# Moving three groups of ScalarE instructions among the T_inv and X copies of a gated delta-rule kernel

## The chip, the cores and the metric

The kernel runs on one core of one Trainium2 chip. The metric is the device time of one execution in microseconds; a profile of one execution gives the rows below. Engines are named as in the profile: PE is TensorE (PEld its weight loads), DVE VectorE, ACT ScalarE, POOL GpSimd, SP SyncE.

## The reference

A layer norm, an attention layer with a gated delta rule (4 sequences of 1024 tokens, 16 heads of 128), a residual, a layer norm, and a mixture of two of six experts with gelu, with a residual. The change touches the attention only:

```python
q = _short_conv(hidden_states @ Wq, conv_q).reshape(B, T, H, DK)      # conv of 4 taps, then silu
k = _short_conv(hidden_states @ Wk, conv_k).reshape(B, T, H, DK)
v = _short_conv(hidden_states @ Wv, conv_v).reshape(B, T, H, DV)
q = _l2norm(q) * SCALE
k = _l2norm(k)
...
def step(S, inp):
    qt, kt, vt, gt, bt = inp
    S = S * jnp.exp(gt)[..., None]
    err = jnp.einsum('bhk,bhkv->bhv', kt, S)
    delta = bt[..., None] * (vt - err)
    S = S + kt[..., None] * delta[:, :, None, :]
    ot = jnp.einsum('bhk,bhkv->bhv', qt, S)
    return (S, ot)
...
gate = (hidden_states @ Wg + bg).reshape(B, T, H, DV)
y = o * jax.nn.silu(gate)
y = y * jax.lax.rsqrt(jnp.mean(y * y, -1, keepdims=True) + EPS) * norm_w
```

## The kernel before, in words

The kernel has three parts: a first one (layer norm, transposes, decays), the attention's loop, and the mixture. The loop goes over units. A unit is one head and one chunk of 128 tokens of all 4 sequences, so there are 16 x 8 = 128 units, and one tile is 128 partitions by 512 columns (4 sequences by 128). Instead of stepping through tokens, a unit solves a triangular system: a matrix inverse is built by doubling block sizes in levels 1 to 6.

The work is a software pipeline written out by hand. In each step of `walk` (line 610 on) different stages belong to different units: z (n+1) is projected, a (n) is convolved and normalised, m (n-1) has its pair products built level by level, b (n-2) has its inverse built and first solution taken, c (n-3) is refined and makes output and state, e (n-4) is stored. Each engine has its own list of calls for a step, in a fixed order, and waits on semaphores; an engine never takes a later call before an earlier one. So a call that waits holds up all calls behind it on its engine.

The calls that matter, and their lines:

- The inverse of unit b at level l passes through three engines. TensorE's `inverse_z(l)` (line 762) multiplies with T_inv, and waits for `t_ready` of level l-1. VectorE's `add_identity_to_z(l)` (line 1090) makes ZI out of it. TensorE's `inverse_xt(l)` (lines 780 and 785) waits for ZI and for X, and gives the next T and X in PSUM. ScalarE's `take_t(l)` (line 1319) and `take_x(l)` (line 1328) copy them to SBUF.
- TensorE has other work between these, in the order `output()`, `project(3, (3,))` (the gate's projection, line 720), `inverse_z(4)`, `next_state()`, `level(3)` (line 739), `inverse_xt(4)`, `project(0, (0,))`, `inverse_z(5)`, `project(0, (1,))`, `level(4)`, `inverse_xt(5)`, `project(0, (2,))`, `inverse_z(6)`, `right_side()` (lines 816 and 820), `level(5)`, `inverse_xt(6)`.
- ScalarE's `square_output()` (line 1349) squares the gated output yg of unit c, which VectorE's `gated_output()` (line 1115) makes. `silu_gate()` (lines 1286 and 1289) carries over one column of the gate and applies silu to the next gate, out of the projection's PSUM bank. `silu_squares(w)` (lines 1263 and 1266) waits for the last tap of the convolution of the queries (w = 0) or the keys (w = 1), applies silu, and squares the result; GpSimd's `squares_left` goes on from there, and TensorE's `sums` sums the squares.
- VectorE's order around it is `add_identity_to_z(4)`, `convolve(1, (1,))`, `gated_output()`, `scale(3)`, `keep_pairs(3)`, `add_identity_to_z(5)`, `convolve(1, (2, 3))` (line 1025), `next_state()` (line 1127), `last_query()` (line 998, in the last unit of a head), `halo` (lines 986 and 988), `scale(4)` (line 1040), `keep_pairs(4)`, `add_identity_to_z(6)`.

Of the kernel before, what the change touches and what calls it, by code (L numbers as in the profile page):

```python
# [103 lines left out]
def attention(nc, ctx, env):  # L104
# [464 lines left out]
    def wait(eng, sig, unit, k):  # L569
        eng.wait_ge(sig.sem, sig.at(unit, k))  # L570
# [34 lines left out]
    def all_first_sides(tile, l):  # L605

        return sides(tile, l, 0, COUPLES, 0, COUPLES * P >> (l + 1))
# [10 lines left out]
    def by_batch(ap):  # L618
        return ap.rearrange("p (b t) -> p b t", b=B)
# [605 lines left out]
    def _(act):  # L1225
        def step(s):
# [30 lines left out]
            def silu_squares(w):  # L1257
                if a is None:
                    return
                wait(act, qk_conv_steps, a, (w + 1) * (TAPS - 1))  # L1260
                if w == 0 and m is not None:
                    wait(act, unit_ready, m, 1)
                nc.scalar.activation(silu[:, w], conv[:, w].rearrange("p b t -> p (b t)"),  # L1263
                                     ACT.Silu).then_inc(silu_ready.sem, 1)
                wait(act, silu_ready, a, w + 1)
                nc.scalar.activation(squares[:, w], silu[:, w], ACT.Square).then_inc(squares_ready.sem, 1)
# [10 lines left out]
            def silu_gate():  # L1277

                if b is None:
                    return  # L1280
                if c is None:
                    nc.scalar.activation(gate[:, :, 0], ident[:, 0:B], ACT.Copy, scale=0.0).then_inc(gate_carried.sem, 1)
                else:
                    wait(act, yg_ready, c, 1)
                    wait(act, gate_ready, c, 1)
                    nc.scalar.activation(gate[:, :, 0], gate[:, :, P], ACT.Copy).then_inc(gate_carried.sem, 1)
                wait(act, gate_carried, b, 1)
                wait(act, gate_projected, b, 1)
                nc.scalar.activation(gate[:, :, 1:1 + P], by_batch(bank[1][:]), ACT.Silu,
                                     bias=bg_col[s.par_b][:, 0:1]).then_inc(gate_ready.sem, 1)  # L1290

            def tail_squares():
                act.wait_ge(tail_steps, H * TAPS)
                nc.scalar.activation(tail_q[:], tail_conv[:], ACT.Silu).then_inc(tail_q_steps, 1)
                act.wait_ge(tail_q_steps, 1)
                nc.scalar.activation(tail_sq[:], tail_q[:], ACT.Square).then_inc(tail_q_steps, 1)
# [18 lines left out]
            def take_t(l):  # L1315
                if b is None:
                    return
                wait(act, t_done, b, l + 1)
                nc.scalar.activation(all_first_sides(T_inv, l),  # L1319
                                     bank[5][:, 0:UC // 2].rearrange("p (turned m s) -> p turned m s", turned=2, s=1 << l),  # L1320
                                     ACT.Copy).then_inc(t_ready.sem, 1)

            def take_x(l):

                if b is None:
                    return
                wait(act, x_done, b, l)
                nc.scalar.activation(all_second_sides(X[b % 2], l),  # L1328
                                     bank[2][:, 0:UC // 2].rearrange("p (turned m s) -> p turned m s", turned=2, s=1 << l),
                                     ACT.Copy).then_inc(x_ready.sem, 1)  # L1330

            def take_right_side():
                if b is None:
                    return
                wait(act, u_done, b, 1)
                nc.scalar.activation(U_r[:], bank[7][:], ACT.Copy).then_inc(u_ready.sem, 1)
                nc.scalar.activation(U_sb[:], bank[7][:], ACT.Copy).then_inc(u_kept.sem, 1)
# [7 lines left out]
            def square_output():  # L1345
                if c is None:
                    return
                wait(act, yg_ready, c, 1)
                nc.scalar.activation(y_sq[:], yg[:], ACT.Square).then_inc(y_sq_ready.sem, 1)
# [57 lines left out]
            silu_squares(0)  # L1407
            if m == LAST_UNIT:
                tail_squares()
            take_t(4)  # L1410
            take_x(4)
            square_output()
            silu_gate()
            take_t(5)
            take_x(5)
            silu_squares(1)
            take_right_side()
            take_x(6)
            take_projection(0)
# [12 lines left out]
            first_tap(1)  # L1432

        walk(act, step)
        act.wait_ge(tail_yg_ready, 1)
        nc.scalar.activation(tail_y_sq[:], tail_yg[:], ACT.Square).then_inc(tail_y_sq_ready, 1)
# [477 lines left out]
```

## Time and profile before

| what | value |
|---|---|
| time, median of 3 runs | 5606.85 us (5605.89 to 5609.65) |
| the profiled execution's own time | 5605.89 us |
| its span, first to last instruction | 5604.1 us |
| mean granted TensorE clock | 0.984 |
| PE busy | 5387.1 us (96%) |
| DVE busy | 4337.5 us (77%) |
| ACT busy | 3052.0 us (54%) |
| POOL busy | 1744.4 us (31%) |
| costliest group, line 720 (projections) | 2126.6 us |

Busy time is the sum of the durations of an engine's instructions. Matmuls are pipelined, so a matmul's duration is longer than the distance to the next one; the starts of the weight loads tell more closely when TensorE goes on. A bracket at the end of a row in order of time gives the idle time of the engine before the instruction and what ended it.

### The profile page before, as it was taken

What the parts mean: (1) busy time and instruction counts of PE and PEld (TensorE: products, weight loads), DVE (VectorE), ACT (ScalarE), POOL (GpSimd) and SP (SyncE); (2) the same over time, 40 slices, a digit from 0 to 9 for tenths busy, and PEclk for the clock granted to TensorE, in tenths of its full rate; (3) what the DMA queues carried; (4) which work ended last, traced back from release to release, by engine and by line L of the source; (5) the groups of instructions that cost most, each with busy time, mean ns of one, the idle gap of its engine ahead of it and who ended that gap; (6) DMA issues with size and microseconds to landing.
All of it is one profiled execution on the core that took longest, in us unless ns stands there. A gap on an engine that the chain in (4) does not pass through costs nothing. (4 is left out here: it accounts for less than half of the span.)

```text
span 5604.1 us, 86704 instructions
## 1 busy us (share of the span) xinstructions
PE 5387.1 (96%) x28996; PEld 3783.1 (68%) x28996; DVE 4337.5 (77%) x8413; ACT 3052.0 (54%) x5964; POOL 1744.4 (31%) x1767
## 2 busy tenths in 40 slices
PE   5599999999999999999999999999999999899999
PEld 2277777777777777777777777777777777344444
DVE  6699999899999999999989898999999997121110
ACT  3366666666666666666666666666666665000110
POOL 2233333333333333333333333333333332000000
PEclk8799999999999999999999999999999999899999
DMA  2111111111111111111111111111111110331221
GB/s 79 47 30 38 31 38 32 37 31 38 31 38 31 38 31 37 32 37 32 37 32 37 32 37 32 37 31 38 31 39 31 31 31 22 116 106 55 71 77 51
DMA packets 192033, 235.65 MB, mean 42 GB/s; under 512 B 41576, under 2 KB 136424, under 8 KB 187504
## 3 DMA queue, kind: packets, MB, share of 16 engines
q1 hardware_dynamic: 111016, 188.22, 11.4%
q10 hardware_dynamic: 80584, 41.95, 2.6%
q8 instruction: 236, 3.87, 0.3%
q14 instruction: 197, 1.61, 0.1%
HBM read 183.75 MB, written 46.38 MB: 41 GB/s over the span
## 5 line engine op out<-in xcount | busy, mean ns | idle before, releaser
L720 PE MATMUL bank<-xT,weights 128*128 128x512 f32 x4096 | 2126.6, 606 | 33.4 <-PEq L155 33.4
L1465 POOL TENSOR_TENSOR KR<-KR,decay_u 128x256 f32<-128x256 f32 x768 | 672.0, 875 | 1435.7 <-PE bank L739 1435.7
L739 PEld LDWEIGHTS bank<-KQ,KR 128*128 128x128 f32 x7168 | 913.9, 191 | 282.9 <-issue 238.2
L739 PE MATMUL bank<-KQ,KR 128*128 128x128 f32 x7168 | 960.9, 276 | 29.9 <-DVE KQ L1040 28.7
L1025 DVE SCALAR_TENSOR_TENSOR conv<-pre,taps,conv 128x512 f32<-128x512 f32 x1152 | 960.2, 834 | 17.8 <-ACT conv L1254 8.1
L1040 DVE TENSOR_TENSOR KQ<-KQ,decay_u 128x512 f32<-128x512 f32 x896 | 783.6, 875 | 194.4 <-PE bank L739 193.4
L1055 DVE COPY_PREDICATED all_pairs<-level_mask,bank 128x512 f32<-128x512 int32 x896 | 794.7, 887 | 0.0
L720 PEld LDWEIGHTS bank<-xT,weights 128*128 128x128 f32 x4096 | 663.1, 192 | 186.0 <-issue 164.2
L1319 ACT ACTIVATE T_inv<-bank 128x256 fp32r<-128x256 f32 x640 | 250.6, 392 | 696.8 <-PE bank L780 693.1
L762 PE MATMUL bank<-T_inv,pairs 128*128 128x128 f32 x1536 | 569.3, 455 | 3.4 <-ACT T_inv L1319 3.2
L762 PEld LDWEIGHTS bank<-T_inv,pairs 128*128 128x128 f32 x1536 | 291.4, 190 | 369.3 <-issue 297.7
L1664 PE MATMUL bank<-wo,y_in 128*128 128x512 f32 x1024 | 446.6, 595 | 23.6 <-DMA wo<-in_L_attn_Wo 22.4
L1459 POOL TENSOR_TENSOR KR<-KR,decay_u 128x128 f32<-128x128 f32 x128 | 118.4, 925 | 1123.8 <-PE bank L739 1123.8
L1238 ACT ACTIVATE pre<-bank 128x512 f32<-128x512 f32 x384 | 226.5, 590 | 384.5 <-DVE y_rn L1140 256.0
L780 PE MATMUL bank<-ZI,X 128*128 128x64 f32 x2560 | 425.1, 292 | 1.2 <-DVE ZI L1090 1.1
L1090 DVE TENSOR_TENSOR ZI<-bank,ident_each 128x256 fp32r<-128x256 f32 x768 | 318.6, 415 | 116.8 <-PE bank L762 116.6
L780 PEld LDWEIGHTS bank<-ZI,X 128*128 128x128 f32 x2560 | 346.7, 191 | 64.8 <-DVE ZI L1090 45.2
L1477 POOL TENSOR_TENSOR squares_rest<-conv,squares 128x512 fp32r<-128x512 f32 x256 | 364.1, 1422 | 71.1 <-POOL conv L1473 67.5
L1664 PEld LDWEIGHTS bank<-wo,y_in 128*128 128x128 f32 x1024 | 193.0, 191 | 257.0 <-issue 255.3
L1473 POOL TENSOR_TENSOR conv<-silu 128x512 f32<-128x512 f32 x256 | 333.5, 1303 | 17.6 <-ACT silu L1263 17.6
L785 PE MATMUL bank<-X,ZI 128*128 128x128 f32 x1536 | 329.2, 298 | 5.6 <-DVE ZI L1090 5.4
L1328 ACT ACTIVATE X<-bank 128x256 fp32r<-128x256 f32 x768 | 294.6, 384 | 56.4 <-PE bank L785 47.2
(190 smaller groups left out, 8838.3 us busy)
## 6 DMA issues: line engine op xcount, KB each, us to landing
decay_u<-decay_scratch SPq DMA_DIRECT2D x128, 510.0 KB
beta_u<-beta_scratch SPq DMA_DIRECT2D x128, 256.0 KB
y_in<-y_scratch SPq DMA_DIRECT2D x32, 1024.0 KB, 4.8
y_scratch<-y_rn ACTq DMA_DIRECT2D x112, 256.0 KB, 2.3
xt<-in_L_attn_hidden_states SPq DMA_DIRECT2D x8, 1024.0 KB, 5.4
x_in<-in_L_attn_hidden_states SPq DMA_DIRECT2D x28, 256.0 KB, 5.1
out<-o_out ACTq DMA_DIRECT2D x28, 256.0 KB, 2.0
w<-in_L_ffn_W SPq DMA_DIRECT2D x8, 704.0 KB, 4.8
```

What stands on the lines that cost most here:

```text
L720: last = nc.tensor.matmul(bank[w % 2][:], weights[par][:, w, k, :], xT[:, k, u % J * UC:(u % J + 1) * UC], start=k == 0, stop=k == KC - 1)
L739: last = nc.tensor.matmul(to[:, :, i], KR[:, cols(i)], halves(KQ[:, :, cols(i)], l, 1), start=True, stop=True)
L762: last = nc.tensor.matmul(to, pairs[:, l - 1, cols(r)], first_sides(T_inv, l, r), start=True, stop=True)
L780: last = nc.tensor.matmul(bank[5][:, half_cols(i)], X[b % 2][:, cols(i)], halves(ZI[:, cols(couple(i))], l, i // COUPLES), start=True, sto ...
L785: last = nc.tensor.matmul(to, ZI[:, cols(r)], second_sides(X[b % 2], l, r), start=True, stop=True)
L1025: nc.vector.scalar_tensor_tensor(conv[:, w], taps_from(w, t), taps[par][:, w, t:t + 1], conv[:, w], ALU.mult, ALU.add).then_inc(steps.sem, 1)
L1040: nc.vector.tensor_tensor(second_halves, second_halves, pair[:, :, 0:1].unsqueeze(1).to_broadcast([P, 2, blocks, 1 << l]), ALU.mult).then_ ...
L1055: nc.vector.copy_predicated(halves(all_pairs[:], l, 1), mask.bitcast(I32).unsqueeze(1).to_broadcast([P, 2, 2 * half, 1 << l]), src)
L1465: nc.gpsimd.tensor_tensor(firsts, firsts, second.to_broadcast([P, 2, UC >> (l + 2), 1 << l]), ALU.mult).then_inc(keys_scaled.sem, 1)
L1473: nc.gpsimd.tensor_tensor(conv[:, w].rearrange("p b t -> p (b t)"), silu[:, w], silu[:, w], ALU.mult).then_inc(square_ready.sem, 1)
L1477: nc.gpsimd.tensor_tensor(squares_rest[:, w], conv[:, w].rearrange("p b t -> p (b t)"), squares[:, w], ALU.subtract).then_inc(squares_rest ...
L1664: last = nc.tensor.matmul(bank[j % 2][:], y_in[j % 2][:, h, :], wo[:, h, :], start=h == 0, stop=h == H - 1)
```

## The change

On ScalarE, the calls `square_output()` and `silu_gate()` move ahead of `take_t(4)` and `take_x(4)`, and `silu_squares(1)` moves ahead of `take_t(5)` and `take_x(5)`. Nothing else is changed, and no wait is added or removed.

```diff
             silu_squares(0)
             if m == LAST_UNIT:
                 tail_squares()
+            square_output()
+            silu_gate()
             take_t(4)
             take_x(4)
-            square_output()
-            silu_gate()
+            silu_squares(1)
             take_t(5)
             take_x(5)
-            silu_squares(1)
             take_right_side()
             take_x(6)
             take_projection(0)
```

The order of ScalarE before, from level 4 of one unit to the right side. The blocks of 8x16 and 4x32 are those of levels 4 and 5:

```order
L1319 ACTIVATE T_inv<-bank 128x2x8x16
L1328 ACTIVATE X<-bank 128x2x8x16
L1349 ACTIVATE y_sq<-yg 128x512
L1286 ACTIVATE gate<-gate 128x4
L1289 ACTIVATE gate<-bank,bg_col 128x4x128
L1319 ACTIVATE T_inv<-bank 128x2x4x32
L1328 ACTIVATE X<-bank 128x2x4x32
L1263 ACTIVATE silu<-conv 128x512
L1266 ACTIVATE squares<-silu 128x512
L1336 ACTIVATE U_r<-bank 128x512
```

The same place on ScalarE with the change:

```order
L1349 ACTIVATE y_sq<-yg 128x512
L1286 ACTIVATE gate<-gate 128x4
L1289 ACTIVATE gate<-bank,bg_col 128x4x128
L1319 ACTIVATE T_inv<-bank 128x2x8x16
L1328 ACTIVATE X<-bank 128x2x8x16
L1263 ACTIVATE silu<-conv 128x512
L1266 ACTIVATE squares<-silu 128x512
L1319 ACTIVATE T_inv<-bank 128x2x4x32
L1328 ACTIVATE X<-bank 128x2x4x32
L1336 ACTIVATE U_r<-bank 128x512
```

Three instructions now stand ahead of T_inv of level 4 and two more ahead of T_inv of level 5. The rows of the other four engines are the same in both kernels.

## Rows read from the trace of the kernel before

**Rows 1.** The answer for line 1349: lengths in ns, first and last start.

```profile
L1349 ACT ACTIVATE y_sq<-yg x128: 630/632/633, 323.4 to 4759.7; 128x512 f32<-128x512 f32 x128
```

**Rows 2.** Stretches: length, busy time of each engine, granted clock, DMA share, GB/s.

```profile
2434.00:2440.00 6.00, 4.58 (x33) 3.73 (x33) 5.93 (x11) 2.68 (x6) 3.70 (x3) 1.00 0.00 0
1000.00:2000.00 1000.00, 991.49 (x5934) 747.67 (x5933) 900.13 (x1771) 645.24 (x1255) 374.82 (x369) 1.00 0.13 36
4740.00:4800.00 60.00, 27.44 (x101) 19.69 (x102) 10.07 (x21) 12.72 (x21) 0.00 (x0) 0.60 0.38 121
```

**Rows 3.** Waits: who for whom, us in total, times, longest.

```profile
PEld bank L762 <- ACT T_inv L1319: 69.3, 275, 1.6
...
PEld bank L739 <- DVE KQ L1040: 44.6, 55, 1.9
```

**Rows 4.** ScalarE in order of time, one unit: start, length, instruction.

```profile
2603.34 0.63 ACT L1263 ACTIVATE silu<-conv 128x512 f32<-128x512 f32 x1 [2.08 <-DVE conv L1025]
2604.00 0.63 ACT L1266 ACTIVATE squares<-silu 128x512 fp32r<-128x512 f32 x1
2605.03 0.38 ACT L1319 ACTIVATE T_inv<-bank 128x256 fp32r<-128x256 f32 x1 [0.40 <-PE bank L780]
...
2605.57 0.63 ACT L1349 ACTIVATE y_sq<-yg 128x512 f32<-128x512 f32 x1
2606.09 0.21 ACT L1286 ACTIVATE gate<-gate 128x4 f32<-128x4 f32 x1
2606.34 0.69 ACT L1289 ACTIVATE gate<-bank,bg_col 128x512 f32<-128x512 f32 x1
2608.53 0.38 ACT L1319 ACTIVATE T_inv<-bank 128x256 fp32r<-128x256 f32 x1 [1.51 <-PE bank L780]
```

**Rows 5.** TensorE's weight loads in order of time, same unit.

```profile
2605.56 0.19 PEld L762 LDWEIGHTS bank<-T_inv,pairs 128*128 128x128 f32 x1 [0.24 <-ACT T_inv L1319]
2605.99 0.19 PEld L762 LDWEIGHTS bank<-T_inv,pairs 128*128 128x128 f32 x1 [0.24 <-issue]
...
2609.07 0.19 PEld L762 LDWEIGHTS bank<-T_inv,pairs 128*128 128x128 f32 x1 [0.24 <-ACT T_inv L1319]
2609.49 0.19 PEld L762 LDWEIGHTS bank<-T_inv,pairs 128*128 128x128 f32 x1 [0.24 <-issue]
...
2610.91 0.97 PEld L739 LDWEIGHTS bank<-KQ,KR 128*128 128x128 f32 x8
2611.97 0.30 PEld L785 LDWEIGHTS bank<-X,ZI 128*128 128x128 f32 x2
```

**Rows 6.** VectorE in order of time, same unit.

```profile
2602.57 0.74 DVE L1025 SCALAR_TENSOR_TENSOR conv<-pre,taps,conv 128x512 f32<-128x512 f32 x1
...
2604.22 0.68 DVE L1115 TENSOR_TENSOR yg<-bank,gate 128x512 f32<-128x512 f32 x1
...
2606.43 0.40 DVE L1090 TENSOR_TENSOR ZI<-bank,ident_each 128x256 fp32r<-128x256 f32 x1
2606.76 1.52 DVE L1025 SCALAR_TENSOR_TENSOR conv<-pre,taps,conv 128x512 f32<-128x512 f32 x2
...
2611.50 0.41 DVE L1090 TENSOR_TENSOR ZI<-bank,ident_each 128x256 fp32r<-128x256 f32 x1
...
2616.91 0.69 DVE L1040 TENSOR_TENSOR KQ<-KQ,decay_u 128x512 f32<-128x512 f32 x1 [0.18 <-PE bank L739]
```

**Rows 7.** A weight load and VectorE's ZI of the next unit, where ZI waits.

```profile
2624.12 0.19 PEld L762 LDWEIGHTS bank<-T_inv,pairs 128*128 128x128 f32 x1 [0.24 <-issue]
2624.55 0.19 PEld L762 LDWEIGHTS bank<-T_inv,pairs 128*128 128x128 f32 x1 [0.24 <-issue]
...
2624.98 0.42 DVE L1090 TENSOR_TENSOR ZI<-bank,ident_each 128x256 fp32r<-128x256 f32 x1 [0.82 <-PE bank L762]
```

**Rows 8.** Weight loads of level 5 in two other units.

```profile
2436.11 0.97 PEld L739 LDWEIGHTS bank<-KQ,KR 128*128 128x128 f32 x8 [1.43 <-DVE KQ L1040]
...
2541.03 0.97 PEld L739 LDWEIGHTS bank<-KQ,KR 128*128 128x128 f32 x8 [0.58 <-DVE KQ L1040]
```

## The prediction

> **What bounds the kernel now.** I read the page's busy shares first (the table above): TensorE 96%, VectorE 77%, ScalarE 54%, GpSimd 31%. The long middle part is 128 repetitions of one body, the units (ScalarE squares y_sq once in each, x128, from 323.4 to 4759.7) [rows 1]; in a stretch of 1000 us of it TensorE shows 991 us of work at a granted clock of 1.00, and VectorE 900 [rows 2]. So the middle part is as long as TensorE's list of instructions plus whatever holds that list up. Next I read the waits, for what holds TensorE's weight loads. The largest entry with ScalarE as its cause is T_inv of line 1319, 69.3 us in 275 waits, 0.25 us each [rows 3]. That number is not yet a loss: each such wait is one of 0.24 us, and the same 0.24 stands as "issue" where no result is waited for [rows 7]. The places of the loads show that TensorE is full: the two loads of inverse_z(5) stand at 2605.56 and 2605.99, 0.43 apart [rows 5], and so do those at 2624.12 and 2624.55, both with "issue" only [rows 7]. The second load waits there for the matmuls ahead of it, not for T_inv. T_inv arrives in time, with little to spare.
>
> Last I read ScalarE's and VectorE's order in time, in one unit [rows 4, 6]. ScalarE takes T_inv of level 4 at 2605.03 and is done at 2605.41; TensorE's load that needs it stands at 2605.56. The slack is 0.15 us, plus what the first load can be late without moving the second: eight loads in a row last 0.97 and one 0.19 [rows 5], so two that nothing holds start (0.97 - 0.19) / 7 = 0.11 apart, and the first must stand by 2605.88. With 0.06 from a result to its load (below) 2605.82 is the latest end of T_inv that costs nothing. The same at level 5: T_inv ends at 2608.91, loads at 2609.07 and 2609.49, latest free end about 2609.32.
>
> **The change, part by part.** It adds and removes no instruction. On ScalarE it puts five instructions in front of others; TensorE, VectorE, GpSimd and the DMA queue of SyncE keep their rows, and no DMA issue or table load is passed.
>
> 1. y_sq, the carried gate column and the gate come before T_inv and X of level 4. They need VectorE's yg, which ends at 2604.90 [rows 6]; ScalarE's squares end at 2604.63 [rows 4]. y_sq so starts at 2604.93 (an idle ScalarE starts 0.03 after VectorE's end: convolution end 2603.31, silu 2603.34 [rows 4, 6]). From y_sq to the gate column 0.52, from there to the gate 0.25 [rows 4]: the gate starts at 2605.70. It takes 0.69 and its follower overlaps it by about 0.09 (y_sq with 0.63 is followed after 0.52): T_inv starts at 2606.30 instead of 2605.03, and ends at 2606.68. The load follows 0.06 later, as it does after VectorE's ZI (end 2611.91, load 2611.97 [rows 5, 6]), at 2606.74, its pair at 2606.85. Before it was at 2605.99. Loss on TensorE: **0.86 us**. The gate's own inputs are no obstacle, since its projection is long computed.
> X of level 4 is late too (end about 2606.96), but inverse_xt(5), which needs it, comes behind inverse_z(5), a projection and the eight loads of level(4) on TensorE, so that costs nothing.
>
> 2. What waits behind this: inverse_z(5) feeds VectorE's ZI of level 5. Before, ZI starts at 2606.43, 0.44 after the second load; where VectorE really waits for such a matmul the distance is 0.43 (load 2624.55, ZI 2624.98, with a wait of 0.82) [rows 7]. VectorE has no slack here and moves with TensorE, by 0.85.
>
> 3. Silu and square of the keys come before T_inv and X of level 5. They need the last of the two convolution taps that VectorE does behind this ZI: end 2608.28 before [rows 6], 2609.13 now. Silu 2609.16; square 0.66 later [rows 4], 2609.82; T_inv of level 5 after 0.53, 2610.35; end 2610.73; load 2610.79; its pair 2610.90. Before: 2609.49. TensorE is now 1.41 late, of which 0.86 is the first loss: the second is **0.55 us**. Before, T_inv of this level went first and silu ran in ScalarE's idle time behind it (1.51 us idle ahead of T_inv [rows 4]); that idle time is the cover that goes. The squares reach GpSimd earlier on TensorE's clock; GpSimd is not waited for in the steady state, so that gains nothing.
>
> 4. What is given back. VectorE is 0.85 late, TensorE 1.41, so where TensorE waited for VectorE behind this point the wait shrinks, by 0.56 at most. In the shown unit only X of level 6 waited: level 5's eight loads start at 2610.91 and take 8 x 0.11 = 0.89, the next load stands at 2611.97 and not 2611.80: 0.17 back [rows 5]. Two units of each of the 16 heads are different: in the one in which VectorE also does the last query (line 998, in the last unit of a head) level 5 waits 1.43 for VectorE's KQ, in the one without a product with the state 0.58 [rows 8]. There the whole 0.56 comes back and the unit is later by VectorE's 0.85 alone. Behind this, VectorE waits for TensorE again (0.18 before scale 6 [rows 6]) and both go on together.
>
> Sum: inverse_z and the keys' silu meet in about 125 of the 128 units (at each end one of them is missing). 32 units at 0.85 make 27 us, 93 units at 1.41 - 0.17 = 1.24 make 115 us; together 142 us. The profiled run took 5605.89 us (span 5604.1), 1 us below the median of the three, 5606.85; 5605.89 + 142 = 5748, and by the median 5749.
>
> Bounds of what the trace does not show. The overlap of a follower: from none (the gate's full 0.69, the square's 0.66 as before its dependent) to 0.11; I take the nearest rows, 0.09 and 0.10; without it the unit loses 0.09 + 0.13 more. From the end of T_inv to the load: 0.06 as after ZI, at most 0.15 as now; 0.09 more at each of the two places. All together 0.22 + 0.18 = 0.40 in 93 units and, in the other 32, what falls on the first loss, 0.18: 37 + 6 = 43 us up; down, 0.02 to 0.04 at each place, 5 us.
>
> **A rule weighed: TensorE's clock.** New gaps of 0.86 and 0.55 us in each unit could lower it. The row that is nearest: in the unit with the last query TensorE idles 1.42 us of a stretch of 6 us, and the granted clock is 1.00 there, as over the 1000 us with many such units [rows 2]; it is 0.60 only where TensorE is idle for more than half of 60 us, between the two parts. The rival that follows from the clock stands below. The Trainium skill (TensorE: Matmul & The Clock Gate, "A second HAM failure mode: psum-queue depth-cycling") says that frequent short idle times between groups of matmuls can make the clock swing between its two levels. By that rule each unit would pay again after each gap; by the row it does not.
>
> **Rivals.**
> (a) Only the first loss counts. If silu and square are done before T_inv of level 5 is wanted (if the keys' taps finished earlier, or the loads of inverse_z(6) had more room), the price is 0.86 in each of 125 units, and nothing is given back, since VectorE is as late as TensorE: 107 us, 5713. For it: the second loss is the smaller, and it hangs on VectorE's pace. Against: T_inv of level 5 would have to start by 2609.80 (latest free end 2609.32, plus 0.86, less its 0.38), and silu and square alone occupy ScalarE from 2609.16 to 2610.35; the gap is 0.55 us, more than the bounds above for one place.
> (b) Faster. TensorE's loads of T_inv wait 69.3 us in all [rows 3]. If these waits were real ones, caused by ScalarE's queue being behind, and the new order, which fills the idle 0.40 us ahead of level 4's T_inv, let later instructions of ScalarE start earlier, up to 69 us would go: 5537. It decides for itself from the point where T_inv is late because of ScalarE's instructions behind it in the old order. Against it: T_inv of both levels starts after ScalarE was idle for 0.40 and 1.51 us with its PE result as the cause [rows 4], so nothing of ScalarE's delays it.
> (c) No change, about 5607: the queue of TensorE has more room ahead of inverse_z than I read, or ScalarE's delay falls into waits that exist. The waits for VectorE's KQ sum to 44.6 us [rows 3] over all units and those for ZI to 0.17 x 93 = 16; they cannot take up 142.
> (d) Larger: the clock falls. The rows give a level of 0.60 for a stretch that idles half the time [rows 2]. If a tenth of each unit (35 us from one y_sq to the next; 4436 us over 127 [rows 1]) ran at the lower level, 1.2 GHz, 3.5 us of work would take 7, and 125 units would cost 440 us: about 6190. Smaller shares cost in proportion, and a new wait of 0.5 us in each unit elsewhere (VectorE now moves against TensorE and GpSimd by 0.56, which can lengthen what shares a moment) would give 5749 + 62 = 5811.
>
> **How the numbers follow.** Both losses as worked out 0.76; (a) 0.11; (b) 0.03; (c) 0.03; (d) and other larger cases 0.07. Time 5749 us, the likeliest case, 2.5% slower; its own range is 5730 to 5795. The range for 8 in 10 reaches down over (a) and up over the bounds: 5700 to 5805. What differs by less than 0.2% (11 us) can't be told from no change. Faster by more 0.03, within 0.03, slower by more 0.94.
>
> **What would show it.** In the changed profile T_inv of level 4 starts behind the gate, 1.27 us after its old place relative to the squares before it; the waits of TensorE's loads on line 762 for T_inv grow from 69 us to about 230 (125 x (0.86 + 0.55) on top, less what the 0.24 us already count); ScalarE's idle time ahead of T_inv shrinks; VectorE's wait for inverse_z on line 1090 grows by about 0.85 us x 125, 106 us in all; the waits for KQ and ZI on lines 739 and 785 shrink; the distance from one y_sq to the next becomes about 36.1 us where it was 34.9; granted clock 1.00. I am wrong in the first step if the load after the gate stands within 0.3 us of its old place, in the second if loads on line 762 wait only once in a unit, in the fourth if the unit grows by 1.41 throughout, and altogether if the clock falls or a wait appears on another line.

## The result, and the profile after

The changed kernel takes 5743.07 us (median, 5737.70 to 5747.36); the kernel before, measured beside it, 5607.64. The ratio is 1.0241 (95% interval 1.0223 to 1.0259): 2.4% slower, 135 us. Forecast were 5749 us, 142 more than before, in a range of 5700 to 5805. The spans of the two profiled executions differ by 132.3 us (5736.4 against 5604.1).

The page of the changed kernel, groups of instructions (line, engine, operation, tiles, count | busy, mean ns | idle before and what ended it). They say where the time went:

```profile
L720 PE MATMUL bank<-xT,weights 128*128 128x512 f32 x4096 | 2126.0, 606 | 33.2 <-PEq L155 33.2
...
L762 PE MATMUL bank<-T_inv,pairs 128*128 128x128 f32 x1536 | 495.2, 407 | 109.6 <-ACT T_inv L1319 109.4
...
L1319 ACT ACTIVATE T_inv<-bank 128x256 fp32r<-128x256 f32 x640 | 247.5, 387 | 454.0 <-PE bank L780 451.9
L1090 DVE TENSOR_TENSOR ZI<-bank,ident_each 128x256 fp32r<-128x256 f32 x768 | 319.4, 416 | 199.8 <-PE bank L762 199.7
```

The work is the same: the projections' 4096 matmuls have the same 2126 us. New is that TensorE stands still ahead of line 762 until ScalarE's T_inv is there: 109.4 us between matmuls, which was 3.2 us before, and 323.0 us as the weight loads see it, which was 69.3 [rows 3]. ScalarE itself waits less for TensorE ahead of T_inv (451.9 us, before 693.1), and VectorE waits more for inverse_z (199.7 us, before 116.6), since it is now pulled along.

The waits of the changed kernel (who for whom, us, times, longest) that answer to [rows 3]:

```profile
PEld bank L762 <- ACT T_inv L1319: 323.0, 275, 2.5
...
ACT y_sq L1349 <- DVE yg L1115: 49.0, 128, 5.2
...
PEld bank L739 <- DVE KQ L1040: 22.7, 23, 1.9
```

The wait for VectorE's KQ fell from 44.6 us in 55 times to 22.7 in 23: some of TensorE's lateness was given back there.

One unit of the changed kernel in order of time, ScalarE (answers to [rows 4]):

```profile
2673.79 0.63 ACT L1266 ACTIVATE squares<-silu 128x512 fp32r<-128x512 f32 x1
2674.72 0.63 ACT L1349 ACTIVATE y_sq<-yg 128x512 f32<-128x512 f32 x1 [0.30 <-DVE yg L1115]
2675.26 0.19 ACT L1286 ACTIVATE gate<-gate 128x4 f32<-128x4 f32 x1
2675.49 0.69 ACT L1289 ACTIVATE gate<-bank,bg_col 128x512 f32<-128x512 f32 x1
2676.07 0.38 ACT L1319 ACTIVATE T_inv<-bank 128x256 fp32r<-128x256 f32 x1
...
2678.88 0.63 ACT L1263 ACTIVATE silu<-conv 128x512 f32<-128x512 f32 x1 [2.16 <-DVE conv L1025]
2679.55 0.63 ACT L1266 ACTIVATE squares<-silu 128x512 fp32r<-128x512 f32 x1
2680.08 0.36 ACT L1319 ACTIVATE T_inv<-bank 128x256 fp32r<-128x256 f32 x1
```

and TensorE's weight loads and VectorE in the same unit (answer to [rows 5, 6]):

```profile
2674.79 0.30 PEld L720 LDWEIGHTS bank<-xT,weights 128*128 128x128 f32 x2
2676.50 0.30 PEld L762 LDWEIGHTS bank<-T_inv,pairs 128*128 128x128 f32 x2 [1.40 <-ACT T_inv L1319]
...
2679.14 0.30 PEld L720 LDWEIGHTS bank<-xT,weights 128*128 128x128 f32 x2
2680.50 0.30 PEld L762 LDWEIGHTS bank<-T_inv,pairs 128*128 128x128 f32 x2 [1.06 <-ACT T_inv L1319]
...
2682.02 0.97 PEld L739 LDWEIGHTS bank<-KQ,KR 128*128 128x128 f32 x8
2682.91 0.30 PEld L785 LDWEIGHTS bank<-X,ZI 128*128 128x128 f32 x2
...
2676.98 0.42 DVE L1090 TENSOR_TENSOR ZI<-bank,ident_each 128x256 fp32r<-128x256 f32 x1 [0.69 <-PE bank L762]
...
2680.51 0.68 DVE L1040 TENSOR_TENSOR KQ<-KQ,decay_u 128x512 f32<-128x512 f32 x1
```

and three rows of the kernel before that belong to them, in the unit of [rows 5, 6]:

```profile
2605.02 0.30 PEld L720 LDWEIGHTS bank<-xT,weights 128*128 128x128 f32 x2
2608.52 0.30 PEld L720 LDWEIGHTS bank<-xT,weights 128*128 128x128 f32 x2
...
2609.89 0.68 DVE L1040 TENSOR_TENSOR KQ<-KQ,decay_u 128x512 f32<-128x512 f32 x1
```

How to read them: the two loads of line 762 now stand together ("x2", 0.11 apart) where they were 0.43 apart before [rows 5], the sign that a result was waited for and not TensorE's own list. In the kernel before, a full TensorE takes 0.97 us from a projection's first load to the second load of inverse_z: 2605.99 - 2605.02, and again 2609.49 - 2608.52. Here it is 2676.61 - 2674.79 = 1.82 at level 5 and 2680.61 - 2679.14 = 1.47 at level 6 (the second load of a pair stands 0.11 behind the first): TensorE loses 0.85 and 0.50 us. Behind them, X of level 6 no longer waits for ZI: the load of line 785 stands 0.89 behind the first of line 739, which was 1.06. That gives 0.17 back: 1.18 us for this unit. From the first to the last y_sq it is now 320.6 to 4893.3, 36.01 us a unit, against 34.93 [rows 1].

The clock is not part of it. A stretch of 10 us of this unit with both gaps, and 1000 us of the loop (length, busy time of each engine, granted clock, DMA share, GB/s):

```profile
2674.00:2684.00 10.00, 9.19 (x58) 6.69 (x57) 9.23 (x22) 5.65 (x13) 4.97 (x5) 1.00 0.01 2
...
1000.00:2000.00 1000.00, 972.54 (x5775) 720.72 (x5775) 866.80 (x1725) 621.29 (x1210) 376.59 (x360) 1.00 0.12 34
```

### The profile page after: what moved, and what is told of

It reads as the page before. It is cut to its first block and busy times, and to the rows that moved or that the text cites. A ratio compares the mean times of both kernels' runs of the same rounds, so it can differ in the third digit from the quotient of the medians.

```text
span 5736.4 us, 86704 instructions
## 1 busy us (share of the span) xinstructions
PE 5429.4 (95%) x28996; PEld 3752.5 (65%) x28996; DVE 4294.1 (75%) x8413; ACT 3051.8 (53%) x5964; POOL 1782.9 (31%) x1767
## 5 line engine op out<-in xcount | busy, mean ns | idle before, releaser
L1465 POOL TENSOR_TENSOR KR<-KR,decay_u 128x256 f32<-128x256 f32 x768 | 691.2, 900 | 1536.4 <-PE bank L739 1536.4
L1040 DVE TENSOR_TENSOR KQ<-KQ,decay_u 128x512 f32<-128x512 f32 x896 | 746.2, 833 | 291.9 <-PE bank L739 291.0
L1025 DVE SCALAR_TENSOR_TENSOR conv<-pre,taps,conv 128x512 f32<-128x512 f32 x1152 | 936.8, 813 | 18.0 <-ACT conv L1254 8.3
L762 PEld LDWEIGHTS bank<-T_inv,pairs 128*128 128x128 f32 x1536 | 270.9, 190 | 563.2 <-ACT T_inv L1319 323.0
L762 PE MATMUL bank<-T_inv,pairs 128*128 128x128 f32 x1536 | 495.2, 407 | 109.6 <-ACT T_inv L1319 109.4
L1319 ACT ACTIVATE T_inv<-bank 128x256 fp32r<-128x256 f32 x640 | 247.5, 387 | 454.0 <-PE bank L780 451.9
L1090 DVE TENSOR_TENSOR ZI<-bank,ident_each 128x256 fp32r<-128x256 f32 x768 | 319.4, 416 | 199.8 <-PE bank L762 199.7
L1263 ACT ACTIVATE silu<-conv 128x512 f32<-128x512 f32 x256 | 161.4, 631 | 544.3 <-DVE conv L1025 544.3
L1477 POOL TENSOR_TENSOR squares_rest<-conv,squares 128x512 fp32r<-128x512 f32 x256 | 384.3, 1501 | 71.1 <-POOL conv L1473 71.1
```

Source lines behind the costliest of these rows:

```text
L762: last = nc.tensor.matmul(to, pairs[:, l - 1, cols(r)], first_sides(T_inv, l, r), start=True, stop=True)
L1025: nc.vector.scalar_tensor_tensor(conv[:, w], taps_from(w, t), taps[par][:, w, t:t + 1], conv[:, w], ALU.mult, ALU.add).then_inc(steps.sem, 1)
L1040: nc.vector.tensor_tensor(second_halves, second_halves, pair[:, :, 0:1].unsqueeze(1).to_broadcast([P, 2, blocks, 1 << l]), ALU.mult).then_ ...
L1465: nc.gpsimd.tensor_tensor(firsts, firsts, second.to_broadcast([P, 2, UC >> (l + 2), 1 << l]), ALU.mult).then_inc(keys_scaled.sem, 1)
L1477: nc.gpsimd.tensor_tensor(squares_rest[:, w], conv[:, w].rearrange("p b t -> p (b t)"), squares[:, w], ALU.subtract).then_inc(squares_rest ...
```

## The experiments

The theory (A): two losses of TensorE, each of which is the end of one T_inv copy less the latest end that costs nothing, with a give-back at the places at which TensorE waited for VectorE. Against it stood B, that ScalarE's work ahead of T_inv counts in proportion, and C, that the earlier squares of the keys change how VectorE and GpSimd meet.

**The first half alone.** Only the output's square and the gate move.

```diff
+            square_output()
+            silu_gate()
             take_t(4)
             take_x(4)
-            square_output()
-            silu_gate()
             take_t(5)
             take_x(5)
             silu_squares(1)
```

> The first half of the change alone: y_sq and the gate go ahead of T_inv and X of level 4; silu and square of the keys stay behind T_inv and X of level 5. Theory A (two losses, each set by the end of one T_inv against the moment at which TensorE's load is free): only the first loss, 0.85 us a unit, VectorE as late as TensorE, so nothing is given back: 125 x 0.85 = 106 us, 5714; TensorE's loads on line 762 wait about 1.4 us once in a unit, and 0.24 at level 5. Theory B (what counts is how much ScalarE work stands ahead of the two T_inv copies, 1.27 us here and 1.19 us for silu and square): 52% of 135 us, 5678. Theory C (the loss comes from a changed meeting of VectorE and GpSimd, through the earlier squares of the keys): no loss here, 5608.

Measured: 1.0176 of before (1.0159 to 1.0193), 99 us. A unit of its trace, the loads of line 762 at both levels:

```profile
2621.19 0.30 PEld L720 LDWEIGHTS bank<-xT,weights 128*128 128x128 f32 x2
2622.90 0.30 PEld L762 LDWEIGHTS bank<-T_inv,pairs 128*128 128x128 f32 x2 [1.40 <-ACT T_inv L1319]
...
2626.08 0.19 PEld L762 LDWEIGHTS bank<-T_inv,pairs 128*128 128x128 f32 x1 [0.24 <-ACT T_inv L1319]
2626.51 0.19 PEld L762 LDWEIGHTS bank<-T_inv,pairs 128*128 128x128 f32 x1 [0.24 <-issue]
```

Inverse_z(5) has the first loss (again 0.85 us), the pair of inverse_z(6) is 0.43 apart as before: no second loss. B asked for 70 us, C for none; the interval, 89 to 108 us, leaves both out.

**The second half alone.** Only the keys' silu and square move.

```diff
             square_output()
             silu_gate()
+            silu_squares(1)
             take_t(5)
             take_x(5)
-            silu_squares(1)
             take_right_side()
```

> The second half of the change alone: silu and square of the keys go ahead of T_inv and X of level 5. Theory A: VectorE's ZI of level 5 is on time, the taps end at their old place, T_inv of level 5 ends about 0.95 us later than before and TensorE loses 0.50 to 0.56 us at inverse_z(6); VectorE is not late, so its own wait spots give back 0.17 in 93 units and all of it in the 32 units in which TensorE waits for KQ: 93 x 0.33 to 0.39 = 31 to 36 us, 5639 to 5644. Theory B: 48% of 135 us, 5673. Theory C: the whole 135 us or nearly, 5740.

Measured: 1.0065 (1.0048 to 1.0082), 36 us. B (65 us) and C (the whole) fall; the interval is 27 to 46 us. The two halves are 99 + 36 = 135 us together, as much as the change costs, each with an interval of some 10 us to either side. In its trace the pair at level 6 stands together, 2632.57 and 0.11 later, 1.53 behind the projection's load: a loss of 0.56. It is a little more than the 0.50 of the changed kernel.

```profile
2631.15 0.30 PEld L720 LDWEIGHTS bank<-xT,weights 128*128 128x128 f32 x2
2632.57 0.30 PEld L762 LDWEIGHTS bank<-T_inv,pairs 128*128 128x128 f32 x2 [1.12 <-ACT T_inv L1319]
```

93 units at 0.56 - 0.17 make 36 us. By the distances from y_sq to y_sq it is a little more: the typical unit grows by 0.40 (34.87 to 35.27), eight units of a head by 2.7 and 16 heads by 43 us, still inside the interval.

**The first loss in portions.** Only y_sq, and only the gate, ahead of T_inv of level 4.

```diff
+            square_output()
             take_t(4)
             take_x(4)
-            square_output()
             silu_gate()
```

> Only y_sq goes ahead of T_inv and X of level 4; the gate stays behind them, and the keys' silu too. Theory A: y_sq starts about 0.03 after VectorE's yg, T_inv about 0.52 later, and ends at about the latest free end (0.42 later than before, where 0.41 costs nothing): 0 to 0.1 us a unit, 5608 to 5620. Theory B: 0.52 of 2.46 us of work ahead, 29 us, 5637. Theory C: 5608.

Measured: 0.9999 (0.999 to 1.0009): nothing, where B asked for 29 us. And yet the wait grew:

```profile
PEld bank L762 <- ACT T_inv L1319: 113.9, 275, 1.6
...
2605.80 0.37 ACT L1319 ACTIVATE T_inv<-bank 128x256 fp32r<-128x256 f32 x1
...
2605.35 0.30 PEld L720 LDWEIGHTS bank<-xT,weights 128*128 128x128 f32 x2
2606.22 0.30 PEld L762 LDWEIGHTS bank<-T_inv,pairs 128*128 128x128 f32 x2 [0.57 <-ACT T_inv L1319]
```

T_inv ends at 2606.17, the first load stands at 2606.22 and the pair's second at 2606.33, 0.98 behind the projection's load; the free distance is 0.97. The copy is 0.43 late and TensorE loses 0.01. This is the edge of the slack, and the wait that the profile shows for it went up by 45 us without any effect on the time: 0.33 us of each such wait is the first load being early for its matmul.

```diff
+            silu_gate()
             take_t(4)
             take_x(4)
             square_output()
-            silu_gate()
```

> Only the gate (the carried column, which needs VectorE's yg, and the silu) goes ahead of T_inv and X of level 4; y_sq stands behind them. Theory A: the column starts about 0.03 after yg, the gate 0.23 later, T_inv 0.58 after that; it ends 0.73 later than before, 0.32 of it past the latest free end: 125 x 0.32 = 40 us, 5648. Theory B: 0.75 of 2.46 us, 41 us, 5649 (this run does not part A and B). Theory C: 5608.

Measured: 1.0066 (1.0049 to 1.0083), 37 us, where A had 40 and B 41. In its trace the second load is at 2626.73, 1.29 behind the projection's load at 2625.44: 0.32 us lost, as worked out.

```profile
2625.44 0.30 PEld L720 LDWEIGHTS bank<-xT,weights 128*128 128x128 f32 x2
2626.62 0.30 PEld L762 LDWEIGHTS bank<-T_inv,pairs 128*128 128x128 f32 x2 [0.87 <-ACT T_inv L1319]
```

What is free is a delay of T_inv by about 0.42 us: y_sq alone delays it by 0.43 and costs nothing, the gate alone delays it by 0.74 and costs what goes beyond 0.42. Both together cost 99 us and not 0 + 37, since the slack can be used only once. B has no place for that: by it the parts add up.

**The second loss at its edge.** The changed kernel, with the keys' silu and their square parted.

```diff
             take_t(4)
             take_x(4)
-            silu_squares(1)
+            silu_part(1)
             take_t(5)
             take_x(5)
+            square_part(1)
```

> The changed kernel, but with the keys' silu and their square parted: the silu stays ahead of T_inv of level 5, the square goes behind X of level 5. Theory A: T_inv of level 5 ends about 0.66 us earlier than in the changed kernel, 0.1 before the latest free end, so the second loss is gone and the first stays whole: the time of the kernel with the first half alone, 1.0176 of before, 5713. A rival, D: the second loss comes from ScalarE's switch from silu to the copies or from anything that stands ahead of T_inv, in proportion to its length: half of the second loss stays, 5726.

Measured: 1.0181 (1.0167 to 1.0195), the same as the first half alone (1.0176). So the 0.53 us of the square alone decide over the second loss; the silu ahead of T_inv is free. D, by which half of the second loss stays (5726), lies above the interval, which ends at 5718. The line of T_inv is 1327 in this kernel:

```profile
2624.89 0.63 ACT L1263 ACTIVATE silu<-conv 128x512 f32<-128x512 f32 x1 [2.16 <-DVE conv L1025]
2625.43 0.37 ACT L1327 ACTIVATE T_inv<-bank 128x256 fp32r<-128x256 f32 x1
...
2625.15 0.30 PEld L720 LDWEIGHTS bank<-xT,weights 128*128 128x128 f32 x2
2625.85 0.46 PEld L762 LDWEIGHTS bank<-T_inv,pairs 128*128 128x128 f32 x2 [0.39 <-ACT T_inv L1327]
```

The pair's second load is at 2626.12, 0.97 behind the projection's load: a wait of 0.39 us, 0.15 above the usual 0.24, and none of it a loss.

**The give-back, from the other side.** The changed kernel, and VectorE does the last query and the halo copy behind ZI of level 6.

```diff
-            last_query()
-            halo(z, s.z_first, a, qk_conv_steps, 2 * (TAPS - 1), slice(0, 2), qk_halo_ready)
             scale(4)
             keep_pairs(4)
             add_identity_to_z(6)
+            last_query()
+            halo(z, s.z_first, a, qk_conv_steps, 2 * (TAPS - 1), slice(0, 2), qk_halo_ready)
             convolve(2, (1, 2))
```

> The changed kernel, and on VectorE the last query and the halo copy of the projections go behind ZI of level 6 (from before scale 4). Theory A: in the 32 units in which TensorE waits for KQ of level 5 and ZI of level 6 these waits go (15 to 16 x 0.9 and 15 x 0.7 us), in the others none was left; 25 us less at most than the changed kernel, 5719, less if VectorE is then last before scale 6. Rival: VectorE's sum of work to scale 6 is what counts in these units, and nothing is gained, 5744.

Measured: 1.0204 (1.019 to 1.0218), 5721.41 us, 21 us below the changed kernel (1.0241 against 1.0204; the intervals, from 1.0223 and up to 1.0218, all but touch, so the size is less sure than the direction). By the distances from y_sq to y_sq the gain is in one unit of each head, that of the last query: 37.75 us in the changed kernel, 36.31 here; 16 x 1.44 = 23 us. The typical unit stays at 36.05, and the one without a product with the state goes from 35.70 to 35.62 where 0.7 were expected: there the halo copy lasts only about 0.22 us in the changed kernel, so moving it could give little.

**The same move on the kernel before.**

> The kernel before, and on VectorE the last query and the halo copy go behind ZI of level 6. Theory A: TensorE's wait for ZI of level 6 (0.17 in 93 units, more in 32) goes, but VectorE reaches scale 6 no earlier, where it has only 0.18 us to spare; so 0.17 x 125 = 21 us less at most, 5586 on the scale of 5607. Rival: VectorE is last before scale 6 with nothing to spare, no change. Rival: all of TensorE's waits for KQ and ZI there go, 44.6 + 11.7 + 16 = 72 us less, 5535.

Measured: 0.9969 (0.9957 to 0.998), 17 us less, 5589.35 us: a kernel faster than both. The sum came out near theory A's "21 us less at most", but not by its terms. The typical unit falls from 34.87 to 34.79, by 0.08 and not 0.17, and the unit with the last query from 36.66 to 36.08, by 0.58; eight units of a head together by 1.1, 16 heads by 17 us. The typical unit in this kernel, VectorE and then TensorE's loads of levels 5 and 6:

```profile
2635.50 1.24 DVE L1040 TENSOR_TENSOR KQ<-KQ,decay_u 128x512 f32<-128x512 f32 x1
...
2637.68 0.42 DVE L1090 TENSOR_TENSOR ZI<-bank,ident_each 128x256 fp32r<-128x256 f32 x1
2638.01 0.17 DVE L988 COPY pre<-pre 128x32 f32<-128x32 f32 x1
...
2637.17 0.97 PEld L739 LDWEIGHTS bank<-KQ,KR 128*128 128x128 f32 x8
2638.14 0.30 PEld L785 LDWEIGHTS bank<-X,ZI 128*128 128x128 f32 x2
```

The load of line 785 stands 0.97 behind the first of line 739 (1.06 before, 0.89 is full): VectorE left the halo copy out ahead of ZI, but its KQ product, now side by side with GpSimd's square, took 1.24 us instead of 0.68. VectorE's wait of 0.18 us before scale 6 [rows 6] is gone in this unit. The same move is worth 1.44 us in the last query's unit of the changed kernel and 0.58 here. The room that VectorE had there does not part them: before scale 6 of that unit it waited 0.17 us for TensorE in both. What the traces show is the next meeting. With the halo later, TensorE no longer waits for KQ at level 5 of that unit (1.43 us in the kernel before, 0.94 in the changed one), but it does so at the next eight loads of line 739, here and then in the changed kernel:

```profile
2712.75 0.97 PEld L739 LDWEIGHTS bank<-KQ,KR 128*128 128x128 f32 x8 [1.84 <-DVE KQ L1040]
```

```profile
2783.36 1.09 PEld L739 LDWEIGHTS bank<-KQ,KR 128*128 128x128 f32 x8 [0.44 <-DVE KQ L1040]
```

On the way there VectorE's three short steps of line 1002 took 1.89 us here, with GpSimd at work beside them, and 0.74 us in the changed kernel, where GpSimd stood idle for them; the two taps behind took 2.39 and 1.74. That these lengths are the whole difference was not tried. The rival's 72 us did not come, and the wait of line 739 for KQ even rose in this faster kernel, from 44.6 us in 55 times to 72.2 in 146; most of the new ones are of the usual 0.24 us.

**On top of that move, ZI of level 2 ahead of the residual.** The edit of the run before stands in this one too.

```diff
             normalised_output()
-            take_residual(c, 1)
             add_identity_to_z(2)
+            take_residual(c, 1)
```

> As the run with the halo later on the kernel before, and VectorE's ZI of level 2 goes ahead of the residual. TensorE's loads on line 780 wait for that ZI 0.34 us at most in 125 units, of which 0.24 seem to be the usual spacing: 0.1 x 125 = 12 us less than that run, 5574; at most 0.34 x 125 = 42 less. Rival: the residual is then late for TensorE and nothing is gained, 5586.

Measured: 0.9965 (0.9951 to 0.9978), 5589.74 us. Against the run without this second move no difference can be told; a gain of 12 us would be at the edge of what these intervals show. The wait itself did go, from 45.3 us in 130 times to this:

```profile
PEld bank L780 <- DVE ZI L1090: 2.7, 5, 0.7
```

As with T_inv, a weight load's wait of a third of a microsecond between full stretches was nearly all slack.

## The prediction, point by point: where it held and where a size was off

- **TensorE is full at inverse_z, T_inv comes just in time.** Shown: with y_sq alone ahead, T_inv came 0.43 late and the time stayed (0.9999).
- **The first loss, 0.86 us a unit.** The trace has 0.85, the first half alone cost 99 us, the sum had 107. Each step of the chain was near: y_sq 0.03 to 0.05 after yg, the gate 0.77 after y_sq, T_inv 0.58 after the gate (0.60 assumed).
- **VectorE as late as TensorE.** At ZI the size was a little off: where it waits, ZI of level 5 starts 0.37 after the second load and not 0.43, so VectorE is 0.78 late where 0.85 was reckoned. The prediction had taken 0.43 from a ZI of another level [rows 7]. From the next meeting on it is as late as TensorE all the same: its KQ product of scale 4 starts 1.37 us behind the projection's load in both kernels (2609.89 - 2608.52, 2680.51 - 2679.14). So nothing of the first loss comes back. With the first half alone the typical unit grew from 34.87 to 35.71, by 0.84, and all units from the first y_sq to the last by 106 us; the 99 us of the times stand for 89 to 108.
- **The second loss, 0.55.** The trace has 0.50, and 0.56 with the second half alone; VectorE's taps come 0.07 earlier in the changed kernel than was reckoned. One reading of the prediction is wrong, without effect on the sum: the 1.51 us of idle time that it names as the cover stand ahead of T_inv, while silu and square ran behind it, ahead of line 1336, which still waited 0.85 us. Shown by the second half alone (36 us), and by parting silu from square, which takes it away.
- **The give-back, 0.17 in 93 units and 0.56 in 32.** The 0.17 stands in the trace. By the distances from y_sq to y_sq the typical unit grew by 1.18, where 1.24 was forecast, and the one without a state product by 0.82 (34.88 to 35.70), where 0.85 was. For the last query's unit these distances mislead. They give 1.09 for it (36.66 to 37.75) and 0.85 for the one behind it (35.19 to 36.04), but y_sq now starts when VectorE's yg is there, in all 128 units (the row with 49.0 us); with y_sq alone ahead, which cost no time, the same two units already read 36.93 and 34.93. From TensorE's first load of line 816 in one unit to that in the next they went from 36.95 to 37.75 and from 34.90 to 36.05 (medians over the heads): 0.80 and 1.15, close to the 0.85 and 1.24 of the forecast. The unit behind the one without a state product grew by 1.33 (34.72 to 36.05), about the two losses together with nothing back; moving the halo in the kernel before left it at 34.72, so it had no such wait. The prediction did not set this unit apart. A TensorE that waits for VectorE's KQ in the last query's unit is also shown from the other side: with the last query and the halo moved, 21 us came back.
- **The sum**: 142 forecast, 135 measured, with an interval of 125 to 145 us, so the times do not part the two. By the distances eight units of a head grew by 8.81 us, where the terms give 6 x 1.24 + 2 x 0.85 = 9.14; the term that was most mis-sized is the second loss. That 99 + 36 meets 135 to the microsecond is luck: the typical unit grows by 0.84 and 0.40 in the two halves, 1.24 together, and by 1.18 with both.
- **The clock.** Gaps of 0.85 and 0.50 us left it at 1.00 in the 10 us around them and over 1000 us. The prediction's "only" was too narrow: in the first two stretches of 140 us of the kernel before, with TensorE busy for 78.22 and 72.64 us, the granted clock is 0.82 and 0.78. The rule cited from the Trainium skill (TensorE: Matmul & The Clock Gate, "A second HAM failure mode: psum-queue depth-cycling") did not come about here; the measurement decides.
- **What I had wrong in what would show it.** The waits of the loads on line 762 were to be 230 us; they are 323. I had taken the 0.24 us that such a wait has anyway off the loss, where the reverse holds: a late T_inv first uses up the 0.3 us by which the first load is early, and that shows as a wait though it costs nothing. 0.24 + 0.31 + 0.85 = 1.40, the row's number, and 0.24 + 0.32 + 0.50 = 1.06; 125 x (1.16 + 0.82) = 248 on top of 69, which makes 317. VectorE's wait for inverse_z was to grow by 106 us and grew by 83, as it is 0.78 late and not 0.85, and the row shows only 0.69 of that as a wait. The waits of line 785 for ZI were to shrink and went only from 11.7 to 11.0 us: the 0.17 that came back had shown in no wait, only in the distance between loads.

## What to carry to other kernels

Where a kernel is bound by one engine's list, ask of each copy that feeds it not how long it takes but when it must end; work put ahead of it is free to that point and costs its full length beyond. The profile's wait does not give that point: compare the distances between the starts of the engine's own instructions with a place that waits for nothing. And before taking away a wait for a second engine, look at the next place at which the two meet in the same unit: where a wait of 1.84 us stood there afterwards the move was worth 0.58 us, where it was 0.44 us the same move was worth 1.44.

## What the runs showed of the hardware

VectorE's small copy of the halo is of very different length according to its place. The groups of VectorE, of the kernel before and then of the one with the halo later (busy, mean ns):

```profile
L1040 DVE TENSOR_TENSOR KQ<-KQ,decay_u 128x512 f32<-128x512 f32 x896 | 783.6, 875 | 194.4 <-PE bank L739 193.4 <-issue 0.2
L988 DVE COPY pre<-pre 128x32 f32<-128x32 f32 x112 | 71.3, 637 | 0.1
```

```profile
L1040 DVE TENSOR_TENSOR KQ<-KQ,decay_u 128x512 f32<-128x512 f32 x896 | 839.7, 937 | 183.5 <-PE bank L739 174.7
L988 DVE COPY pre<-pre 128x32 f32<-128x32 f32 x112 | 38.6, 345 | 0.0
```

The one place of the halo copy that was moved counts in the 128x32 form. It fell from 637 to 345 ns and the last query's first instruction from 688 to 227, while the KQ products rose from 875 to 937. In one unit each, the kernel before and then the one with the halo later, whose copy of 0.17 us stands at 2638.01 above:

```profile
2609.23 0.75 DVE L988 COPY pre<-pre 128x32 f32<-128x32 f32 x1
...
2608.90 1.04 POOL L1473 TENSOR_TENSOR conv<-silu 128x512 f32<-128x512 f32 x1
```

```profile
2636.47 1.41 POOL L1477 TENSOR_TENSOR squares_rest<-conv,squares 128x512 fp32r<-128x512 f32 x1 [0.28 <-POOL conv L1473]
2638.52 0.80 POOL L1465 TENSOR_TENSOR KR<-KR,decay_u 128x256 f32<-128x256 f32 x1 [0.64 <-PE bank L739]
```

The long copy starts in the middle of GpSimd's square and ends at 2609.98, 0.04 us after it (2609.94). The short one lies between two instructions of GpSimd (2637.88 and 2638.52). This holds throughout. In the kernel before, all 112 copies of this form start while a GpSimd instruction is under way, take 0.17 to 0.90 us, and end 0.03 to 0.14 us after that instruction. With the halo later, 93 start with none under way and take 0.16 to 0.18 us; the other 19 take 0.59 to 1.24 and end 0.03 to 0.04 us after GpSimd's. So a copy that meets a GpSimd instruction lasts until that one is over.

The Trainium skill (GPSIMD Engine Reference, "1. Specifications") says that GpSimd shares its SBUF interfaces with VectorE, and that they contend when a VectorE instruction has two SBUF inputs or runs in a mode with two ports. The rows agree in that the copy's end goes with the end of GpSimd's work beside it. No run took GpSimd's work away alone, and none shows in which mode the copy ran, so that the shared interfaces are the reason is argued and not shown.
